# Gated cross-attention block with mixed adapters: loads in longer rows and another order, products and mixing reordered

### Which function is being tuned?

```python
x = x + tanh(g_xattn[0]) * xattn(layernorm(x), ctx, mask, Wq, Wkv, Wproj, bproj)   # 16 heads of 32, context of 128
x = x + tanh(g_ffn[0]) * ffn(layernorm(x), W, b, ids, weights)

def xattn(x, context, mask, Wq, Wkv, Wproj, bproj):
    q, k, v = heads of x @ Wq, context @ Wkv
    attn = where(mask, -max, q k^T * scale)
    attn = softmax1(attn)            # softmax with one padded score of 0, which is then dropped
    return (attn v) @ Wproj + bproj

def ffn(x, W, b, ids, weights):      # 8 of 32 adapters of 512x512
    return einsum('k,kod,bsd->bso', weights, W[ids], x) + einsum('k,ko->o', weights, b[ids])
```

### Which lines change?

Loads: x comes in two loads with two neighbouring token rows in each partition (before: four loads, one row each). The context, the first keys' and the first queries' weights are one load (`first`), the other keys' weights and those of queries 1 another (`second`), then the values' weights, then those of queries 2 and 3 (`third`). GpSimd issues the adapters behind the arrival of `second`. The projection's weights wait for adapter 1 instead of 3.

Order: queries of the next group stand ahead of the turn of the maxima, keys are made group by group, and all four outputs follow the last scores, with four buffers for the exponentials in place of two. VectorE mixes adapters 1, 2, 3, 4, seven of eight halves ahead of the last maxima; ScalarE scales 0, 5, 6, 7, and GpSimd sums 5, 6, 7 in halves. Projections of the four tiles are interleaved. The row sums' maxima (`z_sums`) go back into their PSUM bank in place of SBUF. The host lays out the weights and the mask for the new loads.

```diff
-        ctx_t = sb("ctx_t", [P, KB, M], F32)
-        wk_sb = sb("wk_sb", [P, KB * C], F32)
-        wq_sb = sb("wq_sb", [P, KB * C], F32)
+        first_sb = sb("first_sb", [P, 3 * KB * P], F32)
+        second_sb = sb("second_sb", [P, 4 * KB * P], F32)
+        third_sb = sb("third_sb", [P, 2 * KB * P], F32)
         wv_sb = sb("wv_sb", [P, KB, C], F32)
...
+        PROBS = (probs[0][:], probs[1][:], second_sb[:].rearrange("p (h n) -> p h n", h=HG), xt[:])
...
+        ctx_t = piece(first_sb, 0)
+        WK = (piece(first_sb, 1), piece(second_sb, 0), piece(second_sb, 1), piece(second_sb, 2))
+        WQ = (piece(first_sb, 2), piece(second_sb, 3), piece(third_sb, 0), piece(third_sb, 1))
...
-        Q_BANK = (None, b4[:], b4[:], b4[:])
-        O_BANK = (b6[:], b6[:], b5[:], sc[:, 0, :])
-        Z_BANK = (b7[:], b7[:], b7[:], sc[:, 1, :])
-        PROJ_BANK = (b4[:], b6[:], sc[:, 2, :], sc[:, 3, :])
-        HT_BANK = (b5[:], b7[:], sc[:, 0, :], sc[:, 1, :])
-        FFN_BANK = (b4[:], b6[:], sc[:, 2, :], b5[:], b7[:])
-
-
-        small_in, ctx_in, wv_in, wp_in, wk_in, wk_rest_in = (
-            sem(n) for n in ("small_in", "ctx_in", "wv_in", "wp_in", "wk_in", "wk_rest_in"))
-        x_in = [sem(f"x_in{t}") for t in range(T)]
...
-            x_v = x.rearrange("(t p) d -> p t d", p=P)
-            for t in range(T):
-                sp.dma_start(x_sb[:, t, :], x_v[:, t, :]).then_inc(x_in[t], 16)
-            sp.dma_start(ctx_t[:], context).then_inc(ctx_in, 16)
-            sp.dma_start(wk_sb[:, group(0)], wk[:, group(0)]).then_inc(wk_in, 16)
-            sp.dma_start(wq_sb[:, group(0)], wq[:, group(0)]).then_inc(wq_in[0], 16)
-            rest = slice(KB * P, KB * C)
-            sp.dma_start(wk_sb[:, rest], wk[:, rest]).then_inc(wk_rest_in, 16)
-            sp.dma_start(wq_sb[:, group(1)], wq[:, group(1)]).then_inc(wq_in[1], 16)
+
+            x_v = x.rearrange("(i p t) d -> p i t d", p=P, t=2)
+            for i in range(2):
+                sp.dma_start(x_sb[:, 2 * i:2 * i + 2, :], x_v[:, i, :, :]).then_inc(x_in[i], 16)
+            sp.dma_start(first_sb[:], first).then_inc(first_in, 16)
+            sp.dma_start(second_sb[:], second).then_inc(second_in, 16)
             sp.dma_start(wv_sb[:], wv).then_inc(wv_in, 16)
-            for g in (2, 3):
-                sp.dma_start(wq_sb[:, group(g)], wq[:, group(g)]).then_inc(wq_in[g], 16)
+            sp.dma_start(third_sb[:], third).then_inc(third_in, 16)
             sp.dma_start(bias_p[:], bproj.partition_broadcast(P)).then_inc(bias_in, 16)
-            sp.wait_ge(w_in[3], 16)
+            sp.wait_ge(w_in[1], 16)
             sp.dma_start(wp_sb[:], wproj).then_inc(wp_in, 16)
...
             pool.wait_ge(index_ready, 1)
+            pool.wait_ge(second_in, 16)
             for k in range(NK):
                 load_adapter(k)
...
-            for n, k in enumerate((5, 6)):
+            for n, k in enumerate((6, 7)):
                 pool.wait_ge(scaled, 3 + n)
-                if n:
-                    pool.wait_ge(pool_mixed, n)
-                nc.gpsimd.tensor_tensor(adapter[4][:], adapter[4][:], adapter[k][:], ALU.add).then_inc(pool_mixed, 1)
+                for i in range(2):
+                    if n:
+                        pool.wait_ge(pool_mixed, i + 1)
+                    nc.gpsimd.tensor_tensor(adapter[5][:, columns_of(i)], adapter[5][:, columns_of(i)],
+                                            adapter[k][:, columns_of(i)], ALU.add).then_inc(pool_mixed, 1)
...
                     act.wait_ge(shift_mm, g + 1)
-                    if g >= 2:
-                        act.wait_ge(pv_mm, g - 1)
-                nc.scalar.activation(probs[g % 2][:, heads, :], sc[:, heads, :], ACT.Exp, scale=SCALE).then_inc(exp_ready, 1)
+                nc.scalar.activation(PROBS[g][:, heads, :], sc[:, heads, :], ACT.Exp, scale=SCALE).then_inc(exp_ready, 1)
...
-            nc.scalar.copy(k_sb[:, 0, :], b5[:, 256:256 + M]).then_inc(k_ready, 1)
+            keep_k(0)
             keep_xt(2)
             keep_xt(3)
             keep_q0(0)
             keep_q0(1)
+            keep_q(1)
+            exponentials(0, A)
+            keep_k(1)
+            exponentials(0, B)
+            keep_k(2)
+            padding(0)
             act.wait_ge(mix_ready, 1)
-            act.wait_ge(k_mm, 2)
-            nc.scalar.copy(k_sb[:, 1:GROUPS, :], b6[:, 0:3 * M].rearrange("p (g m) -> p g m", g=3)).then_inc(k_ready, 1)
             scale_adapter(0)
-            padding(0)
-            exponentials(0, A)
-            exponentials(0, B)
-            keep_q(1)
+            keep_q(2)
+            exponentials(1, A)
+            exponentials(1, B)
+            keep_k(3)
+            padding(1)
+            keep_q(3)
+            exponentials(2, A)
+            exponentials(2, B)
+            padding(2)
+            scale_adapter(5)
+            scale_adapter(6)
             act.wait_ge(v_mm, 1)
             nc.scalar.activation(v_sb[:], b7[:], ACT.Copy, scale=tanh_g[:, 0:1]).then_inc(v_ready, 1)
-            padding(1)
-            exponentials(1, A)
-            exponentials(1, B)
-            keep_q(2)
             act.wait_ge(bias_mm, 1)
             nc.scalar.copy(bias_f[:], b6[:]).then_inc(bias_f_ready, 1)
-            padding(2)
-            exponentials(2, A)
-            exponentials(2, B)
-            keep_q(3)
-            scale_adapter(4)
-            padding(3)
             exponentials(3, A)
             exponentials(3, B)
-            scale_adapter(5)
-            scale_adapter(6)
+            padding(3)
+            scale_adapter(7)
 
             def keep_ht(t):
                 act.wait_ge(ht_mm, t + 1)
                 nc.scalar.copy(ht[:, :, tile(t)], four(HT_BANK[t])).then_inc(ht_ready, 1)
 
-            normalise(T, h_ready)
-            normalise(T + 1, h_ready)
-            keep_ht(0)
-            normalise(T + 2, h_ready)
-            keep_ht(1)
-            normalise(T + 3, h_ready)
-            keep_ht(2)
-            keep_ht(3)
+            for t in range(T):
+                normalise(T + t, h_ready)
+                keep_ht(t)
 
...
-                n = (1, 2, 3, 7).index(k)
+                n = (1, 2, 3, 4).index(k)
...
-                dve.wait_ge(pool_mixed, 2)
+                dve.wait_ge(pool_mixed, 3 + i)
...
             maxima(0)
+            quarter_maxima(1)
+            maxima(1)
             add_adapter(1, 0)
             add_adapter(1, 1)
-            quarter_maxima(1)
-            maxima(1)
             add_adapter(2, 0)
-            add_adapter(2, 1)
             quarter_maxima(2)
             maxima(2)
-            divide(0)
+            add_adapter(2, 1)
             add_adapter(3, 0)
+            add_adapter(3, 1)
+            add_adapter(4, 0)
             quarter_maxima(3)
             maxima(3)
+            divide(0)
+            add_adapter(4, 1)
             divide(1)
             divide(2)
             divide(3)
-            add_adapter(3, 1)
-            add_adapter(7, 0)
-            add_adapter(7, 1)
+            add_pool_sum(0)
             add_x1(0)
-            add_pool_sum(0)
+            add_pool_sum(1)
             add_x1(1)
-            add_pool_sum(1)
             add_x1(2)
             add_x1(3)
...
-                pe.wait_ge(exp_ready, 2 * g + 2)
+                pe.wait_ge(exp_ready, 2 * g + 2 if g != 2 else 2 * GROUPS - 1)
                 if g == 0:
                     pe.wait_ge(v_ready, 1)
                     pe.wait_ge(bias_f_ready, 1)
                 if g == 1:
+                    pe.wait_ge(q_ready, GROUPS - 1)
+                    pe.wait_ge(max_x_ready, GROUPS)
+                if g == 3:
                     pe.wait_ge(o_ready, 1)
-                if g == 2:
-                    pe.wait_ge(z_ready, 2)
...
-                if t == 0 and g == 0:
+                if t < 2 and g == 0:
                     pe.wait_ge(wp_in, 16)
-                    pe.wait_ge(q_ready, 3)
-                if t == 1 and g == 0:
+                    pe.wait_ge(exp_ready, 2 * GROUPS)
+                if t >= 2 and g == 0:
                     pe.wait_ge(o_ready, 2)
                 pe.wait_ge(o_ready, g + 1)
...
-            pe.wait_ge(ctx_in, 16)
-            pe.wait_ge(wk_in, 16)
+            pe.wait_ge(first_in, 16)
             pe.wait_ge(zero_ready, 1)
-            keys(0, b5[:, 256:256 + M]).then_inc(k_mm, 1)
+            keys(0)
+            queries_0(0, (0, 1))
             transpose_x(2)
+            queries_0(0, (2,))
             transpose_x(3)
-            pe.wait_ge(wq_in[0], 16)
-            for i in range(2):
-                pe.wait_ge(xt_ready, 2 * i + 2)
-                queries(0, (b4, b7)[i][:, 0:HALF], half(i)).then_inc(q0_mm, 1)
+            queries_0(0, (3,))
             pe.wait_ge(mask_ready, 1)
             pe.wait_ge(eye_ready, 1)
-            masks(range(HG))
+            masks((0, 1))
+            queries_0(1, range(KB))
+            masks((2, 3))
             scores(0)
-            pe.wait_ge(wk_rest_in, 16)
```

(152 more changed lines are left out.)

37 lines of the change are left out of this document (19 added, 18 removed).

### Where does the old version spend its time?

How to read it: one execution, slowest core, us unless ns; L and a number is a source line. 1 busy time by engine, 2 the same in 40 slices (tenths; PEclk the granted TensorE clock), 3 DMA queues, 4 the chain that set the end, 5 groups by cost and what they waited for, 6 DMA issues and landing times.

```text
span 100.6 us, 941 instructions; the slowest of 8 cores (96.8 to 100.6 us)
## 1 busy us (share of the span) xinstructions
PE 80.9 (80%) x332; PEld 40.2 (40%) x332; DVE 57.9 (58%) x86; ACT 31.3 (31%) x41; POOL 40.5 (40%) x45
## 2 busy tenths in 40 slices
PE   4984099949299999999899689947990469999990
PEld 3752099719243334332341222403430315455670
DVE  2357500000985479509797899999999993202211
ACT  5037014110739009320295099400000354320100
POOL 2273877770000099900000003999305599900000
PEclk9999957999999999999999999999999999999999
DMA  2979899999999999999610000000000000022041
GB/s 33 297 191 122 260 423 397 292 251 293 213 320 238 287 326 309 378 355 381 290 46 0 0 10 0 0 0 0 0 0 0 0 0 0 0 104 103 1 156 53
DMA packets 4067, 15.42 MB, mean 153 GB/s; under 512 B 472, under 2 KB 856, under 8 KB 2784
## 3 DMA queue, kind: packets, MB, share of 16 engines
q0 software_dynamic: 1184, 8.41, 25.0%
q1 hardware_dynamic: 2736, 6.82, 23.8%
q10 hardware_dynamic: 144, 0.15, 0.6%
HBM read 14.32 MB, written 1.05 MB: 153 GB/s over the span
## 4 chain that ended last, share of the span: by engine, by line
PE 41%; DVE 25%; another core or an unknown queue 13%; DMA 7%; issue 5%; POOL 3%; ACT 1%; SPq 1%; DVEq 0%; POOLq 0%
PE b L641 11%; PE b L477 10%; DMA x_sb<-in_x 7%; DVE adapter L386 5%; DVE quarter_max L351 5%; PE sc L641 3%; PE sc L511 3%; DVE z_x L369 3%; PE b L495 3%; PE sc L501 3%; POOL rstd L195 2%; DVE bn L343 2%; PE b L538 2%; DVE z_sums L366 2%
## 5 line engine op out<-in xcount | busy, mean ns | idle before, releaser
L351 DVE TRANSPOSE_TENSOR_REDUCE quarter_max<-sc 128x64 f32<-128x2048 f32 x4 | 9.3, 2316 | 20.0 <-remote 13.4
L233 POOL TENSOR_TENSOR adapter<-adapter 128x2048 f32<-128x2048 f32 x2 | 9.0, 4518 | 19.4 <-ACT adapter L273 19.3
L477 PE MATMUL b<-xt,wq_sb 128*128 128x512 f32 (+1 forms) x40 | 15.4, 522 | 0.0
L386 DVE SCALAR_TENSOR_TENSOR adapter<-adapter,mix 128x1024 f32<-128x1024 f32 x8 | 13.9, 1774 | 0.0
L641 PE MATMUL b<-adapter,ht 128*128 128x512 f32 (+1 forms) x32 | 11.1, 489 | 1.0 <-ACT ht L329 1.0
L256 ACT ACTIVATE xn<-x_sb,shift,rstd 128x512 f32<-128x512 f32 x6 | 4.9, 814 | 19.7 <-POOL shift L197 19.7
L195 POOL TENSOR_TENSOR rstd<-var_eps,minus_half 128x1 f32<-128x1 f32 x8 | 6.5, 816 | 8.4 <-DVE var_eps L347 8.3
L477 PEld LDWEIGHTS b<-xt,wq_sb 128*128 128x128 f32 x40 | 7.3, 198 | 5.0 <-issue 4.6
L552 PE MATMUL b<-wp_sb,o_sb 128*128 128x512 f32 x16 | 7.6, 606 | 1.9 <-DVE o_sb L375 1.9
L189 POOL DMA_INDIRECT adapter<-in_ffn_w,w_index x8 | 7.7, 968 | 2.1 <-issue 2.1
L284 ACT ACTIVATE probs<-sc 128x1024 f32<-128x1024 f32 x8 | 7.8, 1022 | 1.2 <-PE sc L522 1.2
(11 more groups left out here) (74 smaller groups left out, 103.7 us busy)
## 6 DMA issues: line engine op xcount, KB each, us to landing
x_sb<-in_x SPq DMA_DIRECT2D x4, 256.0 KB, 4.9
wq_sb<-in_wq SPq DMA_DIRECT2D x4, 256.0 KB, 15.0
wv_sb<-in_wv SPq DMA_DIRECT2D x1, 1024.0 KB
wp_sb<-in_wproj SPq DMA_DIRECT2D x1, 1024.0 KB, 10.8
wk_sb<-in_wk SPq DMA_DIRECT2D x1, 768.0 KB
out<-x_sb SPq DMA_DIRECT2D x3, 256.0 KB, 2.0
ctx_t<-in_context SPq DMA_DIRECT2D x1, 256.0 KB, 6.9
wk_sb<-in_wk SPq DMA_DIRECT2D x1, 256.0 KB, 9.3
```

The lines of the kernel that those rows point to most:

```text
L233: nc.gpsimd.tensor_tensor(adapter[4][:], adapter[4][:], adapter[k][:], ALU.add).then_inc(pool_mixed, 1)
L351: nc.vector.tensor_reduce(quarter_max[:, :, 0:TB], sc[:].rearrange("p h (b i) -> p h b i", i=BLOCK), AX.X, ALU.max, apply_transpose=True). ...
L386: nc.vector.scalar_tensor_tensor(out=adapter[0][:, part], in0=adapter[k][:, part], scalar=mix[:, k:k + 1], in1=adapter[0][:, part], op0=AL ...
L477: last = mm(dst, wq_sb[:, (g * KB + k) * P:(g * KB + k + 1) * P], xt[:, k, tokens], start=(k == 0), stop=(k == KB - 1))
```

### How long did it take before?

| | before |
|---|---|
| time, median of 3 runs | 103.76 us (102.36 to 104.55) |
| time of the profiled execution | 102.58 us |
| its span, slowest core | 100.6 us (96.8 to 100.6 over the cores) |
| PE busy | 80.9 us (80%) |
| DVE busy | 57.9 us (58%) |
| POOL busy | 40.5 us (40%) |
| ACT busy | 31.3 us (31%) |
| chain that ended last | PE 41%, DVE 25%, another core or an unknown queue 13%, DMA 7% |
| moved by DMA | 15.42 MB; 4067 packets, 856 of them under 2 KB |

### Faster or slower?

The kernel now needs 4.4% less time.

| | before | after |
|---|---|---|
| time, median | 103.06 us (4 runs, 101.83 to 104.55) | 97.58 us (4 runs, 96.91 to 98.15) |
| ratio | | 0.9555, 95% interval 0.9424 to 0.9686 |
| profiled execution | 102.58 us | 97.99 us |
| its span, slowest core | 100.6 us (core 5) | 95.9 us (core 1) |
| spans of the eight cores, mean | 98.8 us | 93.0 us |

The kernel is 5.5 us faster.

The account below looks back on a forecast made before the run. Loads bound the start, turns between TensorE and VectorE the middle, VectorE's queue and then TensorE's products the end; 4 + 3.5 + 1 = 8.5 us off 103.76 gave 95.3 us, 8 times in 10 between 91.5 and 99.5.

Parts of the forecast that it names:

- Start: Up to VectorE's first maxima: longer load rows and adapters held back bring scores near 18 us, maxima near 20; 4 us less.
- Middle: First to last maxima, 28.6 us: two sets of outputs leave, next queries fill TensorE's wait; net 3.5 us less.
- The seven adapter parts between the maxima: Middle: seven adapter parts instead of five stand between VectorE's maxima, counted against the gain within the net 3.5 us.
- End: After the last maxima: 6.41 us of adapter parts leave VectorE's queue, but outputs and divisions follow; only 1 us less.
- The interleaved projections: End: products fill the 3.72 us TensorE waited ahead of a transpose of the second normalisation; within the 1 us.
- The way to a slower kernel: Late adapters hold VectorE's last maxima, divisions run into GpSimd's additions; 106 us; slower by over 2% given 0.05.

### Why was the prediction right in its direction and wrong in its parts?

The forecast was 95.3 us, 8.5 less than before: 4 from the start (up to VectorE's first maxima), 3.5 from the middle (the turns between TensorE and VectorE, up to the last maxima), 1 from the end. The kernel took 97.58 us against 103.06, ratio 0.9555 (0.9424 to 0.9686), inside the range of 91.5 to 99.5. Over the cores the gain was 5.8 us: 0.3, 3.3 and 2.2. That the time fell into the range is in part luck: 3.7 us counted for the start did not come, and 1.2 us of the end came on top by a mechanism that was not forecast.

The main cause of the outcome is the order of the work. With the order changed and the loads left as they were, the kernel took 98.3 to 99.6 us, ratio 0.969, and had 3.1 of the middle's 3.3 us; with the loads changed and the order left, the four cores that can be compared took 97.4 us against 97.8 to 98.3. In the end of the kernel it is where GpSimd's adapter sums lie against VectorE's queue, since VectorE's operations with two inputs in SBUF wait for them: with the whole mixing as before put back, the kernel took 102.5 to 103.1 us, ratio 0.983 (0.973 to 0.993), most of the gain gone, on a chip where the changed kernel with only its projections in the old order took 97.6 to 98.7.

- **Start, forecast 4 us, measured 0.3: the step that failed.** Longer rows and adapters held back were to bring the first operands, and with them the first maxima, earlier. The size was read from one core, the slowest, whose first maxima stood at 25.17 us. The others stood at 17.3 to 24.2, mean 20.5; after, the mean is 20.2. Under the new order the new loads even cost time here: with the old loads the first maxima stood at 18.5 us, and the wait that holds the adapters back is not the reason, as without it they stood at 20.5. The new loads have 864 packets fewer, but the transfers' share was full (9 tenths or more in nearly every slice) in both kernels, and the first scores came at 16.6 to 20.8 us after, 16.0 to 21.8 before. The waits with an unnamed release that made core 5 late did not vanish. Before, two other cores had them behind the first maxima (ScalarE idle for 8.61 and 8.96 us, first turns of 14.05 and 14.94 us). After, core 1 has one of 3.11 us in front of its first exponentials, and with the lower clock behind it (keys 1.92 us instead of 1.16) its first turn is 14.5 us instead of 8.65 (13.6 in the kernel before). That one core sets the span. What releases these waits the trace does not name.
- **Middle, forecast 3.5, measured 3.3: the size right, the reasons half right.** Only one set of outputs left the stretch, not two: the second stood at 53.65 us, behind the last scores at 52.58. The one that left gained nothing, as two of the values' products took its place in the third turn (8.5 us before, 8.7 after). The second turn fell from 11.2 to 8.64 us on every core. TensorE was busy nearly through it before, and of its products the values' (2.84 + 1.02 us) and the bias product (1.12 us) left it, while keys (1.16 us) and a quarter of the values' products (1.02 us) came in: 2.8 us less by these rows. With the values gone the next queries (3.9 us) fill TensorE's wait during the maxima, as forecast. This is read from the rows; no run moved these products one by one. The seven adapter parts between the maxima cost at most 0.2 us, by which the third turn grew. The rest, 0.9 us, is the first turn, where cores differ by their own waits.
- **End, forecast 1, measured 2.2, by another mechanism.** The forecast took the 6.41 us of three adapter parts behind the divisions as VectorE's work that leaves the queue. It was 3.7 us of work and 2.75 of waiting for GpSimd, and 2.75 more lay hidden in an addition of 16 columns. With the three parts put back behind the divisions and GpSimd's sums left early, the end was 45.3 us, as good as with the change; with GpSimd's sums late as well it was 50.0. TensorE's wait ahead of the second normalisation's transposes fell from 3.72 us on six cores and 2.0 on two to 1.27 on all, and with it went the lower clock behind it: before, the next four products took 0.9 to 1.7 us more than their 1.88 on six of the eight cores. The interleaved projections, which the forecast had filling this wait, were not needed for it: in their old order the end was 44.0 us, and the kernel with 97.6 to 98.7 us (ratio 0.936, on another chip) no slower. The addition of 16 columns was freed by its input going back into PSUM; no run put that alone back, so its share of the 2.2 us is open.
- **The way to a slower kernel** had later adapters landing too late for VectorE's queue. It was ScalarE's queue that met them: on one early core it waited 2.0 us for gathers, and the end there was 49.4 us instead of 44.4. With the old loads under the new order this wait was 1.8 to 5.6 us on six cores, and the end 48.6. Here the loads do count: order and loads together gave more than the two alone (3.9 us from the order alone, 0.4 to 0.9 from the loads alone on four cores, 5.8 together). Removing only the wait for the second load ahead of the gathers changed nothing that could be seen (96.83 us in one run, span mean 92.9).

### What carries over to other kernels?

Before a row is taken for work, its duration is to be held against the same operation elsewhere in the trace: an addition of 16 columns at 2.93 us, or a group of three at 6.41 with 1.27 for most, is a wait in disguise, and what moves it is the other engine's schedule. On eight cores a forecast is to be made from all of them, since the slowest core's own delay (25.17 us against a mean of 20.5) is no term of the change. And work that only has to be done "some time" (here the scaling of adapters) should not stand in a queue ahead of what the next stage needs, or a late load holds up the stage.

### What did the runs show of the hardware that was not expected?

- A VectorE operation with two inputs in SBUF waits until GpSimd's running addition ends, however small it is: 2.93 us in place of 0.18 before, 4.02 and 4.33 us in place of 1.27. Three such ends lie at GpSimd's end plus the work that was left: 66.66 against 66.63, 72.36 against 71.28, 63.59 against 62.52. On all eight cores of the kernel before, of the loads alone and of the mixing put back, the adapter part that met a sum ended 1.08 us behind it. With one of the inputs in PSUM the same addition took 0.17 us inside GpSimd's sum.
- It goes the other way too. GpSimd's 128x1 operation for `rstd` took 1.48 to 1.50 us when it met an addition of VectorE on the adapters (1.22 us, both inputs in SBUF), as at 73.01 us with VectorE's at 72.85 on core 1 after, and 0.54 to 0.56 us otherwise: 80 and 176 cases behind the first 60 us of all eight kernels.
- TensorE's granted clock fell to half behind waits of 2.36, 3.65 and 4.66 us, and the products behind them took 1.93 for 1.06, 1.92 for 1.16 and 3.54 for 1.88 us. But behind one and the same wait of 3.71 or 3.72 us in the kernel before, four products took 1.88 us on core 5, where the clock did not fall, and 2.80 to 3.62 us on five other cores, so the length of the wait alone does not tell it.
